# First attention of a two-layer block: from triples of bfloat16 in one 96-row tile per head to pairs of float16 in 64-row tiles that two heads share

### Which function is being tuned?

```python
q = (hidden_states @ Wq.T).reshape(B, S, H, D)      # S = 1024, H = 32, D = 8
k = (hidden_states @ Wk.T).reshape(B, S, H, D)
v = (hidden_states @ Wv.T).reshape(B, S, H, D)
q = _apply_rope(q, cos, sin)
k = _apply_rope(k, cos, sin)
scores = jnp.einsum('bhid,bhjd->bhij', q, k) * scale
bias = jnp.where(in_band, learnable_bias[:, jnp.clip(diag, 0, MAX_BIAS_LENGTH - 1)], 0.0)   # band of 128 below the diagonal
scores = jnp.where(causal[None, None], scores + bias[None], -jnp.inf)
m = jnp.maximum(jnp.max(scores, axis=-1), off)
p = jnp.exp(scores - m[..., None])
denom = jnp.sum(p, axis=-1) + jnp.exp(off - m)
out = jnp.einsum('bhij,bhjd->bhid', p, v) / denom[..., None]
return out.transpose(0, 2, 1, 3).reshape(B, S, Dm) @ Wo.T
```

### What was edited?

Queries and keys are split into two float16 parts instead of three bfloat16 parts, so that a head needs 24 rows of part products and two rows of the maximum, in a block of 32 rows. Two heads' blocks make up a tile of 64 rows: `Q4` holds all four heads of a group in 128 partitions, and `K4` holds the keys twice, each copy with zeros in the other head's rows. A product of head h contracts over 64 rows, heads with even numbers over partitions 0 to 63 and heads with odd numbers over 64 to 127, and both looks take an even and an odd head one behind the other. The second look writes two heads into a pair of PSUM banks, and one exponential reads both, so there are 24 of them for a group instead of 40. The bias products now follow each pair. The ring of the first look has banks 0, 1 and 6. Unread products are issued at more places (`FILL`, and three behind each pair of the early units). The splitting loses one step on VectorE and one on ScalarE, the maxima lose two of six small operations, and the queries of several groups are loaded at once.

```diff
@@ -44,7 +44,7 @@
 BAND = 128
 GH = 4
 NG = H0 // GH
-QK_ROWS = 72
+QK_ROWS = 3 * D0
 ROWS = 96
 STRIP_ROWS = 32
 SEQ = 3 * BAND
@@ -239,11 +240,13 @@
         seq_dram = nc.dram_tensor("seq_dram", (3, NSEQ, SEQ), BF16, kind="Internal").ap()
 
         z = Zone(zone_z)
-        MT3 = z("MT3", [3 * GH, 2, S], BF16)
+        MTR = z("MTR", [2 * GH, 2, HALF], F16)
+        z.at = zone_z + 4096
         oS = z("oS", [P, S], F32)
         zone_kt = z.at
-        KT3 = z("KT3", [P, 3, GH, S], BF16)
-        QT0 = z("QT0", [P, GH, S], BF16)
+        K4 = z("K4", [P, 3, 2, S], F16)
+        z.at += 4096
+        Q4 = z("Q4", [P, NG, S], F16)
         zone_v = z.at
         V32 = z("V32", [P, 2, TB, GH, 32], F32)
         WOA = z("WOA", [P, 2, KT, D], F16)
@@ -277,21 +280,30 @@
         z = Zone(zone_pt)
         rt = z("rt", [P, 4, 2, HALF], F32)
         rs = z("rs", [P, 2, HALF], F32)
-        parts = z("parts", [P, 4, 3, 2, HALF], BF16)
+        parts = z("parts", [P, 4, 2, 2, HALF], F16)
         assert z.at <= 229344, z.at
-        z = Zone(ln_zone)
-        QT2 = z("QT2", [P, 2, GH, S], BF16)
-        assert z.at <= ln_zone + 16384
         wa_raw = Zone(zone_z)("wa_raw", [P, KT, 4 * D], F32)
-        z = Zone(zone_kt + 2 * GH * S)
+        z = Zone(ln_zone + 8192)
         WQK = z("WQK", [P, 2, KT, 2, D], F16)
         WV = z("WV", [P, 2, KT, D], F16)
-        assert z.at <= zone_kt + 6 * GH * S
+        assert z.at <= ln_zone + 16384
         rope = Zone(zone_v)("rope", [P, 2, S], F32)
-        qk_dram = nc.dram_tensor("qk_dram", (2, 3, D0, H0, S), BF16, kind="Internal").ap()
-
-        def queries(g):
-            return QT2[:, g % 3 - 1, :, :] if g % 3 else QT0[:, :, :]
+        qk_dram = nc.dram_tensor("qk_dram", (2, 3, D0, H0, S), F16, kind="Internal").ap()
+
+
+        PART_OF_ROW = ((0, 1, 0), (0, 0, 1))
+
+        def head_block(h):
+            return 64 * (h % 2) + 32 * (h // 2)
+
+        def row_half(h):
+            return slice(64 * (h % 2), 64 * (h % 2) + 64)
+
+        def key_rows(g, h, lo, n):
+            return K4[row_half(h), g % 3, h // 2, lo:lo + n]
+
+        def query_rows(g, h, lo, n):
+            return Q4[row_half(h), g, lo:lo + n]
 
         EXP_BLOCKS, PT_BLOCKS = 18, 24
         z = Zone(zone_f)
@@ -391,7 +403,13 @@
 
         PAIRS = [(h, k) for lo, hi in ((0, 4), (4, N1)) for h in range(0, GH, 2) for k in range(lo, hi)]
         LOOK1 = [(0, h + i, k) for h, k in PAIRS for i in range(2)]
-        LOOK1 += [(g, h, k) for g in range(1, NG) for lo, hi in ((0, 4), (4, N1)) for h in range(GH) for k in range(lo, hi)]
+        LOOK_ORDER = ((0, 3, 1, 2), tuple(range(4, N1)))
+        LOOK1 += [(g, h, k) for g in range(1, NG) for order in LOOK_ORDER
+                  for h0 in range(0, GH, 2) for k in order for h in (h0, h0 + 1)]
+
+        def half_ends(g):
+            return (LOOK_ORDER[0][-1] if g else 3, N1 - 1)
+
         at_look1 = {t: i for i, t in enumerate(LOOK1)}
 
         def head_done(g, h):
@@ -400,7 +418,7 @@
 
         def half_done(g, half):
 
-            return at_look1[(g, GH - 1, (3, N1 - 1)[half])] + 1
+            return at_look1[(g, GH - 1, half_ends(g)[half])] + 1
 
         UNITS2 = [(half, jb) for half in range(2) for jb in range(4 * half + 4)]
         NU = len(UNITS2)
@@ -411,14 +429,8 @@
             i0 = max(HALF * half, P * jb)
             return i0, HALF * (half + 1) - i0
 
-        def score_tiles(u):
-
-            i0, ni = unit_columns(u)
-            return [(0, 1), (2, 3)] if 2 * ni <= HALF else [(0,), (1,), (2,), (3,)]
-
-        first2 = [sum(len(score_tiles(v)) for v in range(u)) for u in range(NU + 1)]
-        N2 = first2[NU]
-        LEAD, LEAD_FIRST, EARLY_PAIRS = 0, 6, 14
+        N2 = 2 * NU
+        LEAD, LEAD_FIRST, EARLY_PAIRS = 0, 6, 16
         PER_UNIT = [[0, 0, 0, 0, 6, 6, 6, 6, 5, 5, 4, 4]]
         PER_UNIT += [[5, 4, 3, 2, 5, 5, 5, 5, 5, 4, 3, 2]] * (NG - 1)
         assert sum(PER_UNIT[0]) == GH * N1 + LEAD - LEAD_FIRST and sum(PER_UNIT[1]) == GH * N1
@@ -440,15 +452,15 @@
             at = i0 - P * UNITS2[u][1]
             return min(2 * P - at, ni), at
 
-        def at_s2(g, u, k):
-
-            return N2 * g + first2[u] + k
-
-        SCORE_BANKS = (2, 3, 4, 6)
-        FIRST_TILES = first2[4]
-
-        def score_bank(i2):
-            return bank[SCORE_BANKS[2 + i2 % 2 if i2 < FIRST_TILES else i2 % 4]]
+        def at_s2(g, u, p):
+
+            return N2 * g + 2 * u + p
+
+        FIRST_TILES = 2 * 4
+        FILL = {0: 2, 4: 4, 5: 2}
+
+        def score_pair(i2):
+            return pair[2 if i2 < FIRST_TILES else 1 + i2 % 2]
 
         def pair_of(n):
             return pair[n % 3 if n < 8 else n % 2]
@@ -463,7 +475,7 @@
             for u in range(NU):
                 RING += [("s", i, 0) for i in look1_at(g, u)] + ([turn(g, u)] if turn(g, u) else [])
         at_ring = {u: i for i, u in enumerate(RING)}
-        RING_BANKS = (0, 1, 5)
+        RING_BANKS = (0, 1, 6)
 
         def ring_bank(use):
             if use == ("o", NG - 1, 1):
@@ -666,31 +678,26 @@
 
             def write_part(u, q):
                 side, half = UNITS[u]
-                dst = qk_dram[side, q, :, :, HALF * half:HALF * (half + 1)].rearrange("(b d) h t -> (d h) b t", b=2)
-                sp.dma_start(dst, parts[:, u, q, :, :]).then_inc(qk_out[half], 16)
-
-            def load_heads(g, cols, done):
-
-                heads = slice(GH * g, GH * (g + 1))
-                to_q = queries(g)
-                for r in range(3):
-                    src = qk_dram[1, :, :, heads, cols].rearrange("a j h t -> (a j) h t")
-                    sp.dma_start(KT3[24 * r:24 * (r + 1), g % 3, :, cols], src).then_inc(done, 16)
-                    n = D0 * (3 - r)
-                    src = qk_dram[0, r:3, :, heads, cols].rearrange("a j h t -> (a j) h t")
-                    sp.dma_start(to_q[24 * r:24 * r + n, :, cols], src).then_inc(done, 16)
-                    if r:
-                        src = qk_dram[0, 0:r, :, heads, cols].rearrange("a j h t -> (a j) h t")
-                        sp.dma_start(to_q[24 * r + n:24 * (r + 1), :, cols], src).then_inc(done, 16)
-
-            def load_group(g):
-                if g == 1:
-                    sp.wait_ge(s["v_mm"], TB // 2)
-                if g in (1, 2):
-                    sp.wait_ge(s["pads"], 2 * g + 2)
-                if g >= 3:
-                    sp.wait_ge(s["s2"], N2 * (g - 2))
-                load_heads(g, slice(0, S), qk_in[g % 3])
+                for a in range(3):
+                    if PART_OF_ROW[side][a] == q:
+                        dst = qk_dram[side, a, :, :, HALF * half:HALF * (half + 1)].rearrange("(b d) h t -> (d h) b t", b=2)
+                        sp.dma_start(dst, parts[:, u, q, :, :]).then_inc(qk_out[half], 16)
+
+            def load_keys(g, cols, done):
+
+                for h in range(GH):
+                    src = qk_dram[1, :, :, GH * g + h, cols].rearrange("a j t -> (a j) t")
+                    sp.dma_start(K4[head_block(h):head_block(h) + QK_ROWS, g % 3, h // 2, cols], src).then_inc(done, 16)
+
+            def load_queries(first, last, cols, done):
+
+                for h in range(GH):
+                    src = qk_dram[0, :, :, GH * first + h:GH * (last - 1) + h + 1:GH, cols].rearrange("a j g t -> (a j) g t")
+                    sp.dma_start(Q4[head_block(h):head_block(h) + QK_ROWS, first:last, cols], src).then_inc(done, 16)
+
+            def keys_ahead(g):
+                sp.wait_ge(s["s2"], N2 * (g - 2))
+                load_keys(g, slice(0, S), qk_in[g % 3])
 
             def quant_load(c):
                 if c < 4:
@@ -711,29 +718,31 @@
             def maxima_rows(g, half):
                 sp.wait_ge(s["m_ev"], 2 * g + half + 1)
                 for h in range(GH):
-                    sp.dma_start(queries(g)[ROWS:ROWS + 3, h, HALF * half:HALF * (half + 1)], MT3[3 * h:3 * h + 3, half, 0:HALF]).then_inc(m_in[half], 16)
+                    sp.dma_start(Q4[head_block(h) + QK_ROWS:head_block(h) + QK_ROWS + 2, g, HALF * half:HALF * (half + 1)], MTR[2 * h:2 * h + 2, half, :]).then_inc(m_in[half], 16)
 
             strips_second(0)
             strips(H0, 1, strip_f)
             for h in range(GH):
                 strip_first(GH + h)
-            sp.wait_ge(s["pads"], 2)
+            sp.wait_ge(s["pads"], 6)
             for half in range(2):
-                for q, done in enumerate(("p_hi", "p_mid")):
+                for q, done in enumerate(("p_hi", "p_lo_d")):
                     for u in (2 * half, 2 * half + 1):
                         sp.wait_ge(s[done], u + 1)
                         write_part(u, q)
-                for u, done, n in (((0, "p_lo_d", 1), (1, "p_lo_d", 2)), ((2, "p_lo_d", 3), (3, "p_lo_d", 4)))[half]:
-                    sp.wait_ge(s[done], n)
-                    write_part(u, 2)
                 sp.wait_ge(qk_out[half], 16 * 6)
-                load_heads(0, slice(HALF * half, HALF * (half + 1)), (qk_first, qk_in[0])[half])
```

(180 more changed lines are left out.)

### What does the profiler show before the change?

The page is one execution under the profiler, slowest core; times in us unless marked ns, Lnnn a source line. Parts: engine busy times, 40 slices in busy tenths (PEclk is TensorE's granted clock), DMA queues, the critical chain, the costliest instruction groups (busy, mean ns, idle before and its releaser), DMA issues. The chain is left out here.

```text
span 955.6 us, 19582 instructions
## 1 busy us (share of the span) xinstructions
PE 876.2 (92%) x7334; PEld 465.2 (49%) x7334; DVE 731.0 (76%) x1675; ACT 601.4 (63%) x1230; POOL 173.4 (18%) x131
## 2 busy tenths in 40 slices
PE   3999889999999999999998887899999999998797
PEld 2344433344344334345544443566666666665444
DVE  7857877788888888735457876699899899898655
ACT  5534323566666667674635645798888888887264
POOL 4010130023432451400002530000000000000154
PEclk9999979999999999999999999899999999999999
DMA  5020342542552451011210100578878777777101
GB/s 122 1 89 3 109 120 51 96 71 61 107 94 57 92 97 42 13 68 47 88 45 0 45 1 1 97 140 123 139 128 147 126 142 131 135 137 133 24 1 45
DMA packets 176918, 75.60 MB, mean 79 GB/s; under 512 B 154648, under 2 KB 172744, under 8 KB 175304
## 3 DMA queue, kind: packets, MB, share of 16 engines
q1 hardware_dynamic: 176824, 74.36, 39.2%
HBM read 30.53 MB, written 5.85 MB: 38 GB/s over the span
## 5 line engine op out<-in xcount | busy, mean ns | idle before, releaser
L1025 ACT ACTIVATE PT<-bank 128x512 f32<-128x512 f32 (+2 forms) x320 | 154.4, 559 | 101.5 <-PE bank L1436 81.6
L1927 DVE CUSTOM_DVE_ANT_0 bank<-bank,stripS 128x128 f32<-128x128 f32 (+1 forms) x224 | 130.0, 605 | 28.0 <-PE bank L1360 27.0
L1631 PE MATMUL pair<-KH,QH 128*128 128x512 f16 (+3 forms) x576 | 116.1, 329 | 10.3 <-ACT P L1106 8.8
L1674 PE MATMUL bank<-PT,VH 128*128 128x128 f16 x1728 | 118.4, 220 | 3.5 <-DMA PT<-PS 3.4
L1674 PEld LDWEIGHTS bank<-PT,VH 128*128 128x128 f16 x1728 | 104.9, 99 | 20.7 <-DMA PT<-PS 4.9
L2091 DVE SCALAR_TENSOR_TENSOR PS<-P,rec,PS 128x1024 f16<-128x1024 f32 (+7 forms) x128 | 103.6, 810 | 13.8 <-ACT PS L1126 10.2
L1360 PE MATMUL bank<-KT,QT 96*128 96x512 bf16 (+2 forms) x336 | 103.0, 331 | 10.4 <-DVE MX L1927 8.5
L782 POOL TENSOR_TENSOR rstd<-veps,mhalf 128x4 f32<-128x4 f32 x12 | 12.3, 1022 | 518.5 <-DVE veps L1781 518.5
L1126 ACT ACTIVATE PS<-P,rec 128x1024 f16<-128x1024 f32 (+7 forms) x128 | 98.0, 766 | 7.2 <-DMA PT<-PS 3.6
L2066 DVE TENSOR_REDUCE mx<-pair 128x1 f32<-128x1024 f32 (+7 forms) x128 | 96.2, 752 | 7.4 <-PE pair L1633 5.4
L1417 PE MATMUL bank<-QT,KT 128*128 128x512 bf16 (+3 forms) x384 | 96.8, 327 | 3.0 <-ACT PT L1025 2.1
(11 more groups left out here) (186 smaller groups left out, 1623.7 us busy)
## 6 DMA issues: line engine op xcount, KB each, us to landing
KT<-qk_dram SPq DMA_DIRECT2D x21, 192.0 KB
stripS<-band_rows SPq DMA_DIRECT2D x28, 128.0 KB, 2.1
qk_dram<-parts SPq DMA_DIRECT2D x12, 256.0 KB, 2.2
stripT<-seq_dram SPq DMA_DIRECT2D x27, 88.0 KB, 8.4
q_raw<-w_gu SPq DMA_DIRECT2D x4, 512.0 KB, 10.5
w_raw<-w_dense SPq DMA_DIRECT2D x2, 1024.0 KB, 6.8
w_raw<-w_q SPq DMA_DIRECT2D x2, 1024.0 KB, 4.8
PT<-PS SPq DMA_TRANSPOSE x128, 3.7
```

The source lines that it names most:

```text
L1025: act.activation(PT[:, n % 4, hs[0]:hs[-1] + 1, 0:ni], src, ACT.Exp).then_inc(s["s2_exp"], 1)
L1631: ins = pe.matmul(out, QH1[:, h % 2, l, P * ib:P * (ib + 1)], KH1[:, r, h // (H1 // GR), HALF * c:HALF * c + nj], start=(i == 0), stop=(i ...
L1674: ins = pe.matmul(to, VH1[:, l, jb, DH * grp:DH * (grp + 1)], turned_block(m, r, jb), start=(jb == 0 and i == 0), stop=(jb == nb - 1 and i ...
L1927: dve.tensor_tensor_reduce(out, out, stripS[:, h, HALF - nj:HALF], 1.0, LOWEST, ALU.add, ALU.max, mx).then_inc(s["s1_max"], 1)
```

### How fast was the old version?

| | before |
|---|---|
| median of 3 runs | 957.25 us (955.23 to 957.99) |
| profiled execution: time, span | 957.63 us, 955.6 us |
| granted TensorE clock, mean | 0.987 of full speed |
| PE busy | 876.2 us (92%), 7334 matmuls |
| DVE busy | 731.0 us (76%) |
| ACT busy | 601.4 us (63%) |
| POOL busy | 173.4 us (18%) |

### What happened to the run time?

Run time stayed within half a per cent, up by 0.43%.

The change made the kernel slightly slower: 960.94 us (median of 5, 959.79 to 962.51) against 957.25 us beside it; the ratio is 1.0043 with a 95% interval of 1.0028 to 1.0058. The forecast was 928 us.

What follows compares the result with a forecast made beforehand. TensorE was taken to bound the kernel before at 34.1 us a group, VectorE the changed one. Savings of 24 us over seven groups, 2 in the last group and 3 in front, 29 in all, gave 928 us, 8 in 10 between 911 and 947.

Steps and rivals of the forecast that it cites:

- TensorE sets the pace of the kernel before: Steady groups of the kernel before: TensorE is the bound, busy 94% at full clock, 32.1 of 34.1 us a group.
- heads on opposite halves of the partitions run side by side: Both looks: heads on partitions 0 to 63 and 64 to 127 overlap, as the 32-column products of the values do.
- this takes 8 us off the two looks of a group: Steady groups: side-by-side heads remove up to 8 us of the looks' 16 us of TensorE columns a group.
- unread products and bias products give back 3 to 4 us: Steady groups: unread products cost TensorE 1.8 us a group, bias products behind every pair some 1 to 2 us of switching.
- VectorE, at 28 us, becomes the bound and the group ends at 30.6 us: Steady groups: TensorE falls to about 28 us, VectorE bounds at 28 us busy; a group takes 30.6 us, 3.5 us less.
- waits between the engines cost 2 to 3 us above the bound: Steady groups: engines wait for each other through three ring banks and two pairs, giving about 30.6 us against 28 us busy.
- the front is worth 3 us: Before the groups: two VectorE steps gone and smaller loads save 4 us, of which early unread products take back 1.
- ScalarE's fewer exponentials save 2 us in the last group: 16 fewer exponentials save ScalarE 3 us a group, showing only in the last group, as 2 us.
- The named way to the other side: Half-height products run one after the other or the clock falls: a group 37 us, the kernel 972 us; slower given 0.10.

### Why was the prediction wrong?

The main cause, with its numbers: in the steady state TensorE's work fell by 0.85 us a group where 4 were forecast, and 1.67 us of new waiting for VectorE came on top. Going by the starts of the products, a group changed by: the two looks -4.09, unread products +2.04, bias products +1.05, transposes and values +0.16, waits +1.67. That makes +0.83; the group's length went from 34.32 to 35.14 us. Over six groups that lost 4.75 us. The stretch up to group 0's second maxima won 4.4 us, thanks to a clock of TensorE that no longer fell there, and the rest lost 2.1.

- **That TensorE sets the pace of the kernel before: nearly right.** With 8.1 us of VectorE's work taken out of each group, the kernel before gained only 9.7 us (957.4 to 947.7 us), and its group stayed at 32.95 of 34.32 us. But VectorE, 29.0 us busy in a group, was close enough behind that any delay between the two shows.
- **That heads on opposite halves of the partitions run side by side: right.** Two products of 512 columns took 0.39 us together, the same as one, and 0.59 us when made full height. Made full height throughout, the changed kernel took 985.6 us, 24.7 more.
- **That this takes 8 us off the two looks of a group: the step that failed.** They lost 4.09 us (18.31 to 14.22). The prediction halved a sum of columns without asking which products have a neighbour of the other half to run beside. Of the 96 products of a group 62 start together with one: 16 pairs of second looks, 7 of first looks, and 8 times a first look beside a second one. Most of the others run alone, and a half-height product alone takes as long as a full one (0.38 us for 512 columns). An estimate from the starts, with 0.216 us for 512 columns: 5.6 us of columns ran beside others, of 7.8 possible. The other 1.5 us went into the starts of the products and the changes between them, which the sum for the looks left out; with both looks back at full height they took 18.89 us, 0.6 more than in the kernel before. What makes up the rest of the 1.5 us is not shown. Issuing the first looks in pairs did not help (963.9 us): with three banks in the ring, the second of a pair often waits for VectorE.
- **That unread products and bias products give back 3 to 4 us: right in size.** They were 2.04 and 1.05 us. The bias products are the same 144 in 18 batches instead of 9, so a further batch costs 0.12 us. Taken out, the unread products gave back 1.5 us a group, and the kernel took 955.6 us; without them TensorE's clock fell to 1.2 GHz for a while in one steady group (0.82 granted over 13 us), which then took 2.6 us more. "Mode switching requires drain", says the Trainium skill, TensorEngine Tiling (Array Packing), section Tiling Modes: the 0.12 us for each further batch is what that would look like, though a change of mode was not measured by itself.
- **That VectorE, at 28 us, becomes the bound and the group ends at 30.6 us: failed.** It followed from the 8 us. TensorE's own work, 31.6 us by the same reckoning, never fell below VectorE's; with VectorE's maxima taken over half of the columns the changed group was still 32.5 us long.
- **That waits between the engines cost 2 to 3 us above the bound: too little (3.57 us), and missed in where they came from and what they were before (1.90 us).** Three first looks now stand in a row behind the values, filling the ring, and the transposes behind them waited 0.83 us for VectorE, three times a group (2.50 us, against 0.37 before). Moving one of the three ahead of the values took 8.6 us off the kernel (952.3 us, a ratio of 0.9941 to the kernel before, 0.9924 to 0.9959). That one place is more than the whole measured loss of 3.7 us. "Tiling speeds up TensorE but not PSUM evacuation", the same page of the Trainium skill says under Performance Considerations; the traces agree, with VectorE's work 28.7 us a group after and 29.0 before, while the two looks took 4.09 us less of TensorE.
- **That the front is worth 3 us: near (4.4 us), by luck.** The first look began 2.1 us earlier (124.7 instead of 126.8 us), where 4 had been forecast. The first maxima came 9.0 us earlier, because the way from there to them took 9.4 us and not 16.4. That is mostly the clock, which no term of the forecast had: in the kernel before it was at 1.2 GHz from 129 to 139 us, behind a wait of 2.17 us for the load of the queries. With full-height products and the full clock the same way took 10.25 us. So, as an estimate, 6.2 of the 7.0 us are the clock and one wait of 0.66 us for ScalarE, and half height gave 0.8. In another run of the kernel before, the same up to here, the clock was at 1.2 GHz for about half as long, and the first maxima came at 140.3 instead of 143.2 us; how the other executions went is not shown. So in these two executions the change would have lost some 6 us more if the clock of the kernel before had held. Then group 0's early looks gave 4.6 us back: there the unread products rose from 2.9 to 10.1 us of TensorE's time while the looks fell by 3.8. The forecast had 1 us for that.
- **That ScalarE's fewer exponentials save 2 us in the last group: about half.** From the last transposes of maxima to the output projection's second half it was 30.2 us before (404.9 to 435.1 us) and 29.3 after (405.6 to 434.9 us).

The named way to the other side, products one after the other or a fallen clock, is not what happened: the products overlapped and the changed kernel's clock stayed at 1.00 in the attention. The loss came about because fewer products overlapped than was reckoned, and through a wait that no row of the kernel before could show, but that the order of issue in the diff could: a ring of three, a burst of three, and a turn behind it.

### What carries over to other kernels?

When products are made to run side by side, count the ones that really have a neighbour of the other half in the order of issue, of whatever kind, and free PSUM for both; a half-height product alone saves nothing. In an in-order engine with a ring of n banks, do not put n uses in a row before another use of the ring: the wait for the reader of the first stands in everyone's way. Price unread products and further changes between shapes of product in the same sum as the gain; here they were 3 of the 4 us won. And look at the clock of the kernel before in every stretch: part of what a change wins there can be a clock that happened to fall.

### What did the runs show of the hardware?

Without unread products the clock did not fall for good but now and then: in one profiled execution it was 0.82 over 13 us in one steady group and 0.83 from 160 to 170 us, with 0.98 over the six steady groups. In the steady group it fell just behind a wait of 0.97 us of TensorE for VectorE, though the same wait in the other groups did not bring it down, and values that take 1.03 us at 2.4 GHz then took 1.94. Unread products do not rule out such a fall: with them, and the first looks issued in pairs, the clock was 0.94 over 26.7 and 26.8 us in two of six groups, which took 1.4 and 1.6 us more.

Half-height products on opposite halves start together also when different engines read their results: a first look, for VectorE, and a second look, for ScalarE, both start at 239.78 us. One exponential over two banks of 512 columns took 1.02 us against two times 0.60.
